# GpSimd leaves the combination of the last sixteen tiles: VectorE takes ten of them, TensorE and ScalarE six

### What does this kernel compute?

```
topk_s, topk_i = jax.lax.top_k(scores, TOP_K)          # two of the four experts
w = jax.nn.softmax(topk_s, axis=-1)
out = jnp.zeros_like(x)
for ei in range(NUM_EXPERTS):
    g = jnp.where(topk_i == ei, w, 0.0).sum(-1)        # a gate per node and expert
    hh = jax.nn.gelu(x @ W1[ei] + b1[ei], approximate=False)
    out = out + g[..., None] * (hh @ W2[ei] + b2[ei])
...
x = x + _L0_ffn_ref(_layernorm(x, axis=-1), ...)
```

### What does the change do?

GpSimd has no part any more in the combination of the last 16 tiles. VectorE takes ten of them (`KEPT_TILES`), in groups of four, four and two, by the same instruction as before. The list `others` holds six tiles. ScalarE multiplies their experts' outputs by the gates as before; TensorE then multiplies the identity (`ident`, as weights) with the four scaled outputs and with the tile's `xs`, and lets PSUM add the five products, each tile in a bank of its own (`others_bank`). ScalarE copies the sum back to `xs` (`keep_sum`), two tiles behind its scaling. The stores are made graph by graph: five for VectorE's tiles and then three for the others, with 128 KB each where there were four of 256 KB.

```diff
-KEPT_BLOCKS = 2
+KEPT_TILES = 10
...
-        others = [(eo_kept[:, t, :], TILES - PAIR * KEPT + t) for t in range(KEPT_BLOCKS * BLOCK_TILES, PAIR * KEPT)]
+        others = [(eo_kept[:, t, :], TILES - PAIR * KEPT + t) for t in range(KEPT_TILES, PAIR * KEPT)]
+        others_bank = [bank_T[:, 0:D], bank_A[:, 0:D]] + [h[:, 0:D] for h in halfH]
...
-            for b in range(KEPT_BLOCKS):
-                sp.wait_ge(s["combined"], BLOCKS + b + 1)
-                rstore(GROUPS - KEPT + BLOCK * b, BLOCK, out_stored[1])
-            for b in range(KEPT // BLOCK - KEPT_BLOCKS):
-                sp.wait_ge(s["others_combined"], BLOCK_TILES * (b + 1))
-                rstore(GROUPS - KEPT + BLOCK * (KEPT_BLOCKS + b), BLOCK, out_stored[0])
+            for g in range(KEPT_TILES // PAIR):
+                sp.wait_ge(s["combined"], BLOCKS + g + 1)
+                rstore(GROUPS - KEPT + g, 1, out_stored[1])
+            for g in range(KEPT - KEPT_TILES // PAIR):
+                sp.wait_ge(s["others_combined"], PAIR * (g + 1))
+                rstore(GROUPS - KEPT + KEPT_TILES // PAIR + g, 1, out_stored[0])
...
-            pool.wait_ge(s["gates_ready"], PARTS)
-            for n, (of, t) in enumerate(others):
-                row = xs[:, t, :]
-                pool.wait_ge(s["gated"], n + 1)
-                pool.tensor_tensor(of[:, 0:2 * D], of[:, 0:2 * D], of[:, 2 * D:4 * D], ALU.add).then_inc(s["sum_chain"], 1)
-                pool.wait_ge(s["sum_chain"], 2 * n + 1)
-                pool.tensor_tensor(of[:, 0:D], of[:, 0:D], of[:, D:2 * D], ALU.add).then_inc(s["sum_chain"], 1)
-                pool.wait_ge(s["sum_chain"], 2 * n + 2)
-                pool.tensor_tensor(row, row, of[:, 0:D], ALU.add).then_inc(s["others_combined"], 1)
...
+            pe.wait_ge(s["agg_out"], 2 * PARTS)
+            for n, (of, t) in enumerate(others):
+                pe.wait_ge(s["gated"], n + 1)
+                for e in range(EXPERTS):
+                    nc.tensor.matmul(others_bank[n], ident[:, :], of[:, e * D:(e + 1) * D], start=(e == 0), stop=False)
+                nc.tensor.matmul(others_bank[n], ident[:, :], xs[:, t, :], start=False, stop=True).then_inc(s["others_in_psum"], 1)
...
             act.wait_ge(s["gates_ready"], PARTS)
-            for of, t in others:
+
+            def gate(n):
+                of, t = others[n]
                 for e in range(EXPERTS):
                     at = slice(e * D, (e + 1) * D)
                     last = nc.scalar.activation(of[:, at], of[:, at], ACT.Identity, scale=gates[:, t, e:e + 1])
                 last.then_inc(s["gated"], 1)
+
+            def keep_sum(n):
+                act.wait_ge(s["others_in_psum"], n + 1)
+                nc.scalar.activation(xs[:, others[n][1], :], others_bank[n], ACT.Identity).then_inc(s["others_combined"], 1)
+
+            gate(0)
+            gate(1)
+            for n in range(2, len(others)):
+                gate(n)
+                keep_sum(n - 2)
+            keep_sum(len(others) - 2)
+            keep_sum(len(others) - 1)
...
-            for b in range(KEPT_BLOCKS):
-                combine(BLOCKS + b)
+            def combine_kept(first, n):
+
+                base = BLOCKS * (EXPERTS - 1) * BLOCK_TILES + (EXPERTS - 1) * first
+                for e in range(EXPERTS):
+                    for u in range(n):
+                        row = xs[:, TILES - PAIR * KEPT + first + u, :]
+                        if e:
+                            dve.wait_ge(s["comb_chain"], base + (e - 1) * n + u + 1)
+                        last = V.scalar_tensor_tensor(row, eo_kept[:, first + u, e * D:(e + 1) * D],
+                                                      gates[:, TILES - PAIR * KEPT + first + u, e:e + 1], row, ALU.mult, ALU.add)
+                        if e < EXPERTS - 1:
+                            last.then_inc(s["comb_chain"], 1)
+                        elif u % PAIR:
+                            last.then_inc(s["combined"], 1)
+
+            combine_kept(0, 4)
+            combine_kept(4, 4)
+            combine_kept(8, KEPT_TILES - 8)
```

More of the change, by code:

```diff
@@ L322, in build @@
                  "gates_e", "gates_exp", "gates_ready", "hh_in_psum", "hh_ready", "eo_in_psum", "eo_used",
-                 "combined", "others_combined", "sum_chain", "gated", "iota_done", "zero_done"]
+                 "combined", "others_combined", "others_in_psum", "gated", "iota_done", "zero_done"]
         s = {n: sem(n) for n in names}
@@ L388, in part_tiles @@
             return m[:, g * PART_TILES:(g + 1) * PART_TILES]
-        others = [(eo_kept[:, t, :], TILES - PAIR * KEPT + t) for t in range(KEPT_BLOCKS * BLOCK_TILES, PAIR * KEPT)]
+        others = [(eo_kept[:, t, :], TILES - PAIR * KEPT + t) for t in range(KEPT_TILES, PAIR * KEPT)]
+        others_bank = [bank_T[:, 0:D], bank_A[:, 0:D]] + [h[:, 0:D] for h in halfH]
+        assert len(others) == len(others_bank)
         block = ctx.enter_context(nc.Block())
@@ L495, in _ @@
             assert loaded == BLOCKS
-            for b in range(KEPT_BLOCKS):
-                sp.wait_ge(s["combined"], BLOCKS + b + 1)
-                rstore(GROUPS - KEPT + BLOCK * b, BLOCK, out_stored[1])
-            for b in range(KEPT // BLOCK - KEPT_BLOCKS):
-                sp.wait_ge(s["others_combined"], BLOCK_TILES * (b + 1))
-                rstore(GROUPS - KEPT + BLOCK * (KEPT_BLOCKS + b), BLOCK, out_stored[0])
-            sp.wait_ge(out_stored[0], 16 * (KEPT // BLOCK - KEPT_BLOCKS))
-            sp.wait_ge(out_stored[1], 16 * (BLOCKS + KEPT_BLOCKS))
+            for g in range(KEPT_TILES // PAIR):
[4 more added lines that the diff above has]
+                rstore(GROUPS - KEPT + KEPT_TILES // PAIR + g, 1, out_stored[0])
+            sp.wait_ge(out_stored[0], 16 * (KEPT - KEPT_TILES // PAIR))
+            sp.wait_ge(out_stored[1], 16 * (BLOCKS + KEPT_TILES // PAIR))
             for p in range(2):
@@ L1537, in combine @@
                 first = b * BLOCK_TILES
[L1538 to L1542, removed]
+                of = eo_back[SLOT_OF[b]]
+                dve.wait_ge(eo_loaded[SLOT_OF[b]], 16 * turns(b))
                 for e in range(EXPERTS):
```

### What does the profiler show before the change?

How to read it: one execution, slowest core, us unless ns; L and a number is a source line. 1 busy time by engine, 2 the same in 40 slices (tenths; PEclk the granted TensorE clock), 3 DMA queues, 4 the chain that set the end, 5 groups by cost and what they waited for, 6 DMA issues and landing times. The chain is left out here.

```text
span 1207.3 us, 18290 instructions
## 1 busy us (share of the span) xinstructions
PE 832.1 (69%) x5404; PEld 695.1 (58%) x5404; DVE 916.9 (76%) x3061; ACT 439.6 (36%) x1069; POOL 613.5 (51%) x553
## 2 busy tenths in 40 slices
PE   0000299999999997988999999999999242323130
PEld 0000178888888885766777777888888132222030
DVE  7999967677888856979699800388888748989877
ACT  1019378775545533543555445200000403030203
POOL 2000000004777760057777777788888777875004
PEclk9999999899999987998999999855555555555555
DMA  7000011112222211121222221000000020606001
GB/s 241 0 0 1 20 36 43 42 43 46 47 59 46 43 8 8 57 73 45 62 79 62 61 79 10 9 7 7 7 7 7 10 48 9 217 9 214 17 22 35
DMA packets 73032, 55.41 MB, mean 46 GB/s; under 512 B 32531, under 2 KB 65684, under 8 KB 72981
## 3 DMA queue, kind: packets, MB, share of 16 engines
q1 hardware_dynamic: 56132, 48.71, 12.7%
q0 software_dynamic: 16384, 5.54, 5.4%
q10 hardware_dynamic: 464, 0.59, 0.1%
HBM read 36.64 MB, written 17.76 MB: 45 GB/s over the span
## 5 line engine op out<-in xcount | busy, mean ns | idle before, releaser
L551 POOL DMA_INDIRECT sb_arena<-table,sb_arena x384 | 465.3, 1212 | 186.2 <-issue 116.7
L535 POOL DMA_INDIRECT sb_late<-lists,sb_window_at x128 | 128.0, 1000 | 316.4 <-ACT sb_window_at L861 274.7
L1276 DVE TENSOR_TENSOR sb_late<-sb_far_lo,sb_iota_lo 128x1792 bf16<-128x1792 bf16 x88 | 96.2, 1093 | 102.2 <-PE ps_four L726 97.5
L726 PE MATMUL ps_four<-sb_late 128*128 128x64 bf16 x1232 | 158.8, 301 | 4.6 <-DVE sb_late L1278 0.6
L726 PEld LDWEIGHTS ps_four<-sb_late 128*128 128x128 bf16 x1232 | 141.7, 143 | 21.5 <-DVE sb_late L1278 16.3
L699 PEld LDWEIGHTS ps_four<-sb_we,sb_arena 128*128 128x128 f32 x1024 | 119.1, 191 | 27.1 <-issue 27.1
L699 PE MATMUL ps_four<-sb_we,sb_arena 128*128 128x128 f32 x1024 | 131.3, 281 | 0.0
L690 PE MATMUL ps_H<-sb_x2nT,sb_we 128*128 (+1 forms) x512 | 124.2, 387 | 0.0
L884 ACT ACTIVATE sb_arena<-ps_H,sb_be_c 128x256 f32<-128x256 f32 x256 | 106.7, 471 | 28.9 <-PE ps_H L690 27.1
L633 PE MATMUL ps_four<-sb_arena 128*128 128x256 f32 x128 | 35.5, 402 | 118.2 <-DVE sb_var L1136 118.2
L690 PEld LDWEIGHTS ps_H<-sb_x2nT,sb_we 128*128 128x128 f32 x512 | 94.9, 195 | 10.9
(11 more groups left out here) (237 smaller groups left out, 1511.7 us busy)
## 6 DMA issues: line engine op xcount, KB each, us to landing
outputs<-sb_arena SPq DMA_DIRECT2D x24, 512.0 KB, 2.7
sb_arena<-outputs SPq DMA_DIRECT2D x12, 1024.0 KB, 5.4
sb_arena<-in_adj SPq DMA_DIRECT2D x32, 256.0 KB, 2.8
sb_arena<-table,sb_arena POOLq DMA_INDIRECT x384, 2.8
sb_x2nT<-in_L_ffn_edge_index SPq DMA_DIRECT2D x8, 512.0 KB, 7.7
sb_xs<-in_x SPq DMA_DIRECT2D x32, 128.0 KB, 2.2
out_x<-sb_xs SPq DMA_DIRECT2D x16, 256.0 KB, 2.5
sb_late<-lists,sb_window_at POOLq DMA_INDIRECT x128
```

Of the source, the lines that this page charges most:

```text
L535: pool.indirect_dma_start(bk.bitcast(i32)[:, p * WINDOW:(p + 1) * WINDOW], None, lists, bass.IndirectOffsetOnAxis(ap=window_at[:, p:p + 1] ...
L551: pool.indirect_dma_start(rows[:, g, c, o, :], None, table[0:M, :], bass.IndirectOffsetOnAxis(ap=idxT[:, at:at + 1], axis=0), bounds_check ...
L726: last = nc.tensor.matmul(ps_F, hot_lo[k][:, :, c], hot_hi[k][:, :, c], start=(first and c == 0), stop=(end and c == FB - 1))
L1276: V.tensor_tensor(hot_lo[k], far_lo[:, bass.ds(b * FB, FB)].unsqueeze(1).to_broadcast([P, P, FB]), iota_lo[:, :, :], ALU.is_equal)
```

### How fast was the old version?

| | |
|---|---|
| runs | 1210.64, 1210.77 (median), 1213.56 us |
| the profiled execution's own time | 1209.07 us |
| its span, from the first to the last instruction | 1207.3 us |
| mean granted TensorE clock in it | 0.798 of 2.4 GHz |
| busy: VectorE, TensorE, GpSimd, ScalarE | 916.9, 832.1, 613.5, 439.6 us |

### Faster or slower?

Faster: a run takes 0.62% less time than it did.

The changed kernel took 1204.71 us, the median of 7 runs (1201.58 to 1206.37), against 1210.77 (7 runs, 1208.29 to 1215.59): a ratio of 0.9938, with a 95% interval of 0.9915 to 0.9961. It is faster by 6 us where 9.45 were forecast, and lies within the range. A second comparison, with more runs, gave 1204.88 (8 runs) against 1214.19 (27 runs): 0.9924, 0.9900 to 0.9949, which is 9.3 us.

The account below looks back on a forecast made before the run. VectorE's half-pace multiply-adds and GpSimd's late drain bound the last 24 us. Drain 3.0, VectorE's earlier end 5.9, the rest smaller stores less two more queue places: 9.45 us less, 1201.3 us; range 1198.8 to 1206.0.

Parts of the forecast that it names:

- What bounds the end: Last 24 us: VectorE's multiply-adds at half pace while GpSimd adds, and GpSimd's drain ending at 1207.0, setting the span.
- The drain's 3.0 us: Program end: with GpSimd gone its drain ends early, hidden under other work, and SyncE's drain ends last; 3.0 us gained.
- the choice against the page: GpSimd's end drain: trust the trace row's 8.42 us over the skill page's about 12 ns for boilerplate drains.
- The rival that the tail belongs to any program's end: Program end: the 3 us tail is not GpSimd's and stays; chance 0.06 with the clock rise, 0.02 without.
- 40 x 0.263: VectorE's 40 multiply-adds at the pace without GpSimd: 10.6 us, end at 1193.9; 5.9 us of the gain.
- The rival on its pace: VectorE's half pace comes from the tiles' place or ScalarE, not GpSimd: 0.9 us slower, 1211.7; chance 0.03.
- 5.1 had been assumed: TensorE's new f32 products: granted clock rises from 0.50 about 5 us after their start, at 1189.8; bounds 2.9 us and never.
- The rival without a rise: TensorE's clock stays at 1.2 GHz and TensorE sets the end: gain of 6.0 us, 1204.8; chance 0.18.
- the rival on the other side: TensorE's products accumulating into one bank don't overlap, 0.42 us a record: 1216.4, slower; chance 0.03.
- the lower bound of 0.388: ScalarE's six new copies out of PSUM: not under 0.388 us (same size in SBUF), not over 0.490; 0.40 taken.
- Stores: SyncE's eight 128 KB stores, VectorE's first: the last issued at about 1195.3, as late as copy 5, landing in 2.2 us.
- From the span to the runs: Whole kernel: the span's 9.45 us gain subtracted from the runs' median, 1210.77 - 9.45 = 1201.3.

Follow-up runs that it names:

- vector_all: The changed kernel with all sixteen tiles on VectorE, ScalarE and TensorE having no part in the combination; 1207.78 us, ratio 0.9951.
- pool_early: The changed kernel with eight 128x128 f32 additions on GpSimd, on memory of its own, once the gates are ready; 1207.62 us.
- pool_last: The changed kernel with one addition of one number per partition on GpSimd after TensorE's last product; 1208.58 us, ratio 0.9959.
- pool_memset: The changed kernel with a memset of one number per partition on GpSimd after TensorE's last product; 1204.70 us.

### Why was the prediction right, and where it was off?

*What bounds the end.* Right: VectorE at half pace beside GpSimd, and GpSimd's drain behind its last instruction. Each was shown by itself, the pace by vector_all and pool_early, the drain by pool_last and pool_memset. VectorE took 0.53 us an instruction beside GpSimd and 0.26 without, and pool_early shows the half pace with no tensor in common. The Trainium skill (SBUF — State Buffer, "Who interferes with whom") says that a VectorE instruction with two inputs in SBUF contends with a GpSimd instruction that reads SBUF; the trace agrees.

*The drain's 3.0 us.* Right: the gap behind SyncE's drain went from 3.2 to 0.1 us. So is the choice against the page. GpSimd's drain took 8.0 to 8.4 us in five profiles. The Trainium skill (VectorE: DVE Perf Modes, "The DRAIN you can't avoid") gives about 12 ns for the program's own drains, and for GpSimd's at the end the measurement decides against it. The rival that the tail belongs to any program's end is out.

*VectorE,* 40 x 0.263: 10.6 us forecast, 10.59 measured. The rival on its pace is out by vector_all.

*TensorE.* The clock rose, 5.8 us after the first product; 5.1 had been assumed. No row gave that figure, it was chosen between 2.9 and never, and that it came near is partly luck: in the six profiles with these products and no others ahead of them the clock rose 4.1 to 5.8 us after the first. An earlier rise would have gained nothing, as the kernel with the 68 products shows. A record at the full clock took 0.111 us (1.11 for ten), not 0.128, which had the last one's length in it; at the low one 0.227 in the first tile and 0.214 in the second, for 0.224. The last product ended 11.1 us after the gates; the forecast had 11.5. Records that accumulate into one bank stand 0.111 us apart though each lasts 0.275 at the full clock (0.214 and 0.421 at the low one), so they overlap, and the rival on the other side is out. The rival without a rise was not met in any profile. By its time alone the result could have been it: 1204.8 us was its figure, 1204.71 was measured. The granted clock in the trace tells the two apart.

*ScalarE's copy* took 0.278 us, below the lower bound of 0.388. That bound came from L973, which also reads a gate for each partition. Without such an operand activations from SBUF are shorter too: in the trace of before L965 takes 0.239 us for 128x64 and L950 0.523 us for 128x384, by which 128x128 would take about 0.30 (an estimate on the line between the two). The prediction says that no row shows a copy out of PSUM in this size; the trace of before has one, into integers (duration in ns, start in us):

```profile
L861 ACT ACTIVATE sb_window_at<-ps_four x1: 258/258/258, 281.3 to 281.3; 128x128 int32<-128x128 f32 x1
```

The last copy was there 0.5 us earlier than forecast, 0.4 of it by TensorE's earlier end; with SyncE's order as it is, that gained nothing.

*Stores.* The forecast saw the last copy and SyncE's queue end together, at 12.0 us. In fact the copy was there at 11.4 and the queue set the last store at 12.1; the order of readiness took 0.9 us off the last part. The landing took 2.0 us, not 2.2, and the last event followed SyncE's drain by 0.1, not 0.25. The sum came out at 14.5 us, for 14.6.

*From the span to the runs.* Here the size was off: 9.45 us were taken from a median of 1210.77, as if what lies ahead of the last part were the same in all executions. It differs by up to 7.4 us from one to the next (gates at 1182.5 to 1189.9), together with TensorE's clock in the graph network and the experts. The first comparison, 7 runs a side, gave 6.1 us, the second 9.3; the last parts gave 9.5 and 9.6. With 0.9915 to 0.9961, the first alone could not have told 9.5 from 6: the 9.45 us hold for the last part, and that the first median fell 3.4 us short of them came from ahead of it, by chance as far as these runs show.

### What carries over to other kernels?

Look at the program's last rows as well as at its last work: the engine whose drain ends last sets the time. On GpSimd that was 8 us after its last instruction here, so in this kernel nothing, however small, should end on it in the last 8 us; additions that ended 12 us before the end cost nothing by their drain. Measure VectorE's pace with GpSimd idle before giving GpSimd a share of its work: here the two together, with ScalarE's scalings, took 16.5 us for what VectorE alone does in 16.9. And where executions differ ahead of the changed part, compare the part from its own start in the trace; the times then only say whether anything else moved.

### What did the runs show of the hardware?

GpSimd's drain at the program's end took 8.43 us behind additions, 8.15 behind one addition of one number, 8.03 behind a memset; at the program's start, behind four memsets, it took 0.18 to 0.19 us in the same kernels. What makes the difference was not tried.

Runs of f32 products brought TensorE's granted clock from 0.50 to 1.00 in every kernel here that had the six tiles' products, in the changed one 5.8 us after the first. The burst of 2.93 us of the earlier trace rows did so once and once not; every profile has four such bursts, and of the 44 in the eleven profiles 12 were followed by a rise. 11.72 us of bf16 products did not bring the clock up.
